# The output bias added to z while the own rows are projected, in a two-layer pair kernel on eight cores

### What is the reference?

```python
# layer 0
z_n = _layernorm(z, norm_g, norm_b)
a = _linear(z_n, Wa, ba) * sigmoid(_linear(z_n, Wga, bga))
b = _linear(z_n, Wb, bb) * sigmoid(_linear(z_n, Wgb, bgb))
x = einsum('bijd,bjkd->bikd', a, b)
x = _layernorm(x, normo_g, normo_b)
pair = z + _linear(x, Wo, bo) * sigmoid(_linear(z_n, Wgo, bgo))
# layer 1
left = pair @ W_left + b_left + pair @ W_eq + b_eq
right_sum = sum(pair @ W_right + b_right, axis=2, keepdims=True)
gate = sigmoid(pair @ W_gate + b_gate)
out = (left * right_sum * gate) @ W_out + b_out
return _layer_norm(out + pair, ln_scale, ln_bias)
```

### What does the change do?

The output bias b_out was added in the last stage by one product a row on TensorE, in which a selecting matrix multiplies a high and a low part of the bias, ahead of the row's three products with W_out into the same bank. Now VectorE adds it to z in the own rows' part of the first stage, once a group of 512 tokens; the sum is stored as scratch and the last stage loads it in place of z. As y then holds the bias too, what the weights make of the bias is taken from the bias columns of gate, left and right, once, at the start of the last stage. The diff, cut to its core:

```diff
@@ -114,13 +114,16 @@
     return dve.scalar_tensor_tensor(root, square, 9.0 / 16.0, root, ALU.add, ALU.mult)
 
 
-def bass_pair_layers(nc, z_all, z_rows, weights, columns, rows, out):
+def bass_pair_layers(nc, z_all, weights, columns, rows, out):
     def scratch(name, size):
         return nc.dram_tensor(name, (D, size + PAD), F32, kind="Internal").ap()[:, 0:size]
 
     b_dram = scratch("b_scratch", TOKENS)
 
-    gate0_dram = nc.dram_tensor("gate0_scratch", z_rows.shape, F32, kind="Internal").ap()
+    z_rows_shape = (TOKENS_OWN // (CT * P), P, CT, D)
+    gate0_dram = nc.dram_tensor("gate0_scratch", z_rows_shape, F32, kind="Internal").ap()
+
+    biased_z_dram = nc.dram_tensor("biased_z_scratch", z_rows_shape, F32, kind="Internal").ap()
 
     with ExitStack() as ctx:
...
@@ -144,7 +147,9 @@
         raw.update((n, raw["weights"][:, k]) for k, n in enumerate(WEIGHTS))
         for n in ("Wg", "Wr", "Wout"):
             const[n] = raw[n]
-        const["bg"] = raw["columns"][:, COLUMNS.index("bg"):COLUMNS.index("bg") + 1]
+        for n in ("bg", "bout"):
+            const[n + "_col"] = raw["columns"][:, COLUMNS.index(n):COLUMNS.index(n) + 1]
+        const["bg"] = const["bg_col"]
         at = 0
         for n, copies in ROWS:
...
@@ -215,6 +220,7 @@
         linear = [sb(f"linear{k}", [D, GROUP]) for k in range(linear_slots)]
 
         gated_b = [sb(f"gated_b{k}", [D, batch]) for k in range(BATCH_RING)]
+        biased_z = [sb(f"biased_z{k}", [P, GT, D]) for k in range(OWN_SLOTS)]
         warm = sb("warm", [P, 1])
         ps_zt = [ps(f"ps_zt{k}") for k in range(turned_ring)]
...
@@ -336,6 +345,7 @@
 
         banked = [ps_factors[:, k * tiles:(k + 1) * tiles] for k in range(3)]
         variance = banked[0]
+        bout_bank = ps_factors[:, GROUP - D:]
 
         def group_factors(g):
...
@@ -354,6 +364,7 @@
             def load(k):
                 done = LOAD_G * (k - LOAD_RING + 1)
                 wait_normed(sp, done)
+                wait(sp, z_biased, min(done, GROUPS_OWN))
                 sp.dma_start(z[k % LOAD_RING], z_all[k]).then_inc(z_loaded[k % LOAD_RING], 16)
 
...
@@ -373,6 +384,12 @@
                 tile = h * GT
                 sp.dma_start(gate0_dram[tile // CT][:, tile % CT:tile % CT + GT], own_gates[h % OWN_SLOTS][:, :, D:])\
                     .then_inc(gate0_stored[h % OWN_SLOTS], 16)
+
+            def store_biased_z(h):
+                sp.wait_ge(z_biased, h + 1)
+                tile = h * GT
+                sp.dma_start(biased_z_dram[tile // CT][:, tile % CT:tile % CT + GT], biased_z[h % OWN_SLOTS][:])\
+                    .then_inc(biased_z_stored[h % OWN_SLOTS], 16)
 
             def wait_stored(batches_before):
...
@@ -399,6 +416,7 @@
                         load(2 * n + k + LOAD_RING)
                     for h in range(BATCH_G * n + 2 * k, BATCH_G * n + 2 * k + 2):
                         if h < GROUPS_OWN:
+                            store_biased_z(h)
                             store_gate0(h)
                 if n == early_loads:
...
@@ -491,6 +510,13 @@
                     dve.tensor_tensor(at[:, u % LB, u // LB], own_bank(u)[:, 0:D], own_gates[h % OWN_SLOTS][:, u % GT, 0:D],
                                       ALU.mult).then_inc(own_gated, 1)
 
+            def bias_z(h):
+
+                wait(dve, biased_z_stored[h % OWN_SLOTS], 16 * (h // OWN_SLOTS))
+                dve.wait_ge(bout_banked, 1)
+                dve.tensor_tensor(biased_z[h % OWN_SLOTS][:], z_tiles(h),
+                                  bout_bank.unsqueeze(1).to_broadcast([P, GT, D]), ALU.add).then_inc(z_biased, 1)
+
             def prepare_own_b():
                 dve.wait_ge(weights_multiplied, len(bias_columns) + 1)
...
@@ -537,6 +563,7 @@
                     dve.wait_ge(rows_loaded, 16)
                     dve.wait_ge(weights_made, centred_b_made + 1)
                     dve.tensor_tensor(const["bo"][:], const["bo"][:], raw["bo_row"], ALU.add).then_inc(weights_made, 1)
+                    dve.tensor_copy(bout_bank, const["bout"][:, 0:D]).then_inc(bout_banked, 1)
 
             def factor_step_between(g, place):
...
@@ -579,6 +606,8 @@
                     if not by_pool(g - 1):
                         apply_gate(g - 1)
                     gate_own(g - 1)
+                if g < GROUPS_OWN:
+                    bias_z(g)
                 if g + LOW_AHEAD < groups:
                     low(g + LOW_AHEAD)
...
@@ -995,10 +1021,12 @@
         ln_scale = of_vector[:, 0:L]
         banked = [of_vector[:, L + k * FT:L + (k + 1) * FT] for k in range(3)]
         mean = of_vector[:, L + 3 * FT:L + 4 * FT]
+        bias_bank = ps_y[:, L:L + 3]
         sum_bank, square_bank = (bank[:, 0:LB * ROWS_OWN] for bank in (of_vector, ps_o[1]))
 
         z_loaded = [sem(f"fz_loaded{k}") for k in range(IN_RING)]
-        bout_made = sem("bout_made")
+        biases_turned = sem("biases_turned")
+        biases_made = sem("biases_made")
         gate0_loaded = [sem(f"fgate0_loaded{k}") for k in range(IN_RING)]
         stored = [sem(f"out_stored{k}") for k in range(CRING)]
...
@@ -1122,6 +1150,8 @@
 
             def transpose_y(n):
                 pe.wait_ge(y_ready, n + 1)
+                if n == 0:
+                    pe.wait_ge(biases_made, 3)
 
                 wait(pe, y_copied, n)
...
@@ -1162,11 +1192,9 @@
                 pe.wait_ge(w_out_ready, n + 1)
 
                 wait(pe, summed, n - 1)
-
-                pe.matmul(ps_o[n % 2][:, 0:L], select[:], bout_parts[:], start=True, stop=False)
                 for t in range(LB):
                     last = pe.matmul(ps_o[n % 2][:, t * D:(t + 1) * D], mixed[n % 2][:, t * P:(t + 1) * P],
-                                     w_out[n % 2][:], start=False, stop=t == LB - 1)
+                                     w_out[n % 2][:], start=True, stop=True)
                 last.then_inc(out_ready, 1)
 
...
@@ -1177,7 +1205,9 @@
             turn_x(0)
             turn_x(1)
             project_x(0)
-            pe.wait_ge(bout_made, 5)
+            for k, n in enumerate(("Wg", "Wle", "Wr")):
+                last = pe.matmul(bias_bank[:, k:k + 1], const[n][:], const["bout_col"], start=True, stop=True)
+            last.then_inc(biases_turned, 1)
             for r in range(steps):
                 step(r)
...
@@ -1203,6 +1233,8 @@
                 act.wait_ge(gate1_in_ready, n + 1)
 
                 wait(act, mixed_ready, n - 1)
+                if n == 0:
+                    act.wait_ge(biases_made, 3)
                 act.activation(gate1[n % 2][:], ps_g[:, 0:L], ACT.Sigmoid, bias=const["bg"][:, 0:1])\
                     .then_inc(gate1_ready, 1)
...
@@ -1383,6 +1415,12 @@
 
             x_factors(0, slice(0, FIRST_FACTORS))
             projection(0)
+            dve.wait_ge(biases_turned, 1)
+            for k, n in enumerate(("bg", "ble")):
+                dve.tensor_tensor(const[n][:, 0:1], const[n][:, 0:1], bias_bank[:, k:k + 1], ALU.subtract).then_inc(biases_made, 1)
+            dve.scalar_tensor_tensor(const["br"][:], bias_bank[:, 2:3], -float(L), const["br"][:], ALU.mult, ALU.add)\
+                .then_inc(biases_made, 1)
+            dve.wait_ge(biases_made, 3)
             for r in range(steps):
                 step(r)
...
@@ -1424,15 +1462,6 @@
                         part(row)
 
 
-            pool.memset(select_rows[:], 0.0).then_inc(bout_made, 1)
-            pool.tensor_copy(bout_parts[:], const["bout"][:]).then_inc(bout_made, 1)
-            pool.wait_ge(bout_made, 2)
-            for k in range(2):
-                pool.memset(select_rows[k * HALF:k * HALF + 1], 1.0)
-            pool.tensor_tensor(bout_parts[HALF:2 * HALF], const["bout"][HALF:2 * HALF],
-                               bout_parts[HALF:2 * HALF].bitcast(F32), ALU.subtract).then_inc(bout_made, 2)
-            pool.wait_ge(bout_made, 4)
-            pool.tensor_copy(select[:], select_rows[:]).then_inc(bout_made, 1)
             gate_projection(0)
             residual0(0)
...
```

More of the change, by code:

```diff
@@ L164, in bass_pair_layers, with project @@
             b_loaded = [shorter.enter_context(nc.semaphore(f"b_loaded{k}")) for k in range(B_RING)]
-            project(nc, z_all, b_dram, gate0_dram, {"weights": weights, "columns": columns, "rows": rows},
+            project(nc, z_all, b_dram, gate0_dram, biased_z_dram, {"weights": weights, "columns": columns, "rows": rows},
                     raw, const, rows_by_token, own_gates, incoming, b_loaded)
             triangle(nc, rows_by_token, incoming, b_loaded, b_dram, x_sum, square_sum, const["identity"],
-                     ((first_gate0, gate0_dram), (first_z, z_rows)))
-        finish(nc, z_rows, gate0_dram, rows_by_token, x_sum, square_sum, out, const, first_gate0, first_z)
+                     ((first_gate0, gate0_dram), (first_z, biased_z_dram)))
+        finish(nc, biased_z_dram, gate0_dram, rows_by_token, x_sum, square_sum, out, const, first_gate0, first_z)
 OWN, OF_B = ("Wa", "Wga", "Wgo"), ("Wb", "Wgb")
```

(15 more changed lines are left out.)

### Where does the old version spend its time?

One profiled execution on the slowest core, in us unless ns is written; L12 is line 12 of the kernel. 1 busy time (PEld: TensorE's weight loads), 2 busy tenths in 40 slices (PEclk: granted clock), 3 DMA queues, 4 the chain that ended last, 5 costly groups with the idle time before them and its releaser, 6 DMA issues. The chain is left out here.

```text
span 1068.6 us, 19621 instructions; the slowest of 8 cores (1062.0 to 1068.6 us)
## 1 busy us (share of the span) xinstructions
PE 995.2 (93%) x5530; PEld 773.1 (72%) x5530; DVE 760.1 (71%) x2099; ACT 787.7 (74%) x1699; POOL 725.6 (68%) x773
## 2 busy tenths in 40 slices
PE   7999999999999999999999969989887779999993
PEld 6899998888888888888888844444444458878782
DVE  7877777999999999999999732222222266878787
ACT  3688888999999999999999953222222225788886
POOL 4777756888888988888898842222222246678785
PEclk9999999999999999999999988888889999999997
DMA  8677877999999999999999869999999943165342
GB/s 262 193 206 186 212 206 206 285 289 275 298 290 282 288 271 308 286 289 280 282 300 290 247 206 326 340 327 340 331 332 335 332 143 119 60 178 176 138 161 118
DMA packets 75515, 266.90 MB, mean 250 GB/s; under 512 B 7057, under 2 KB 26002, under 8 KB 66322
## 3 DMA queue, kind: packets, MB, share of 16 engines
q1 hardware_dynamic: 75410, 265.65, 80.8%
HBM read 171.25 MB, written 94.37 MB: 249 GB/s over the span
## 5 line engine op out<-in xcount | busy, mean ns | idle before, releaser
L682 POOL TENSOR_TENSOR gated_b<-linear,gate 128x512 f32<-128x512 f32 x192 | 248.3, 1293 | 92.9 <-ACT linear L625 92.1
L478 DVE TENSOR_TENSOR zt_low<-ps_zt,zt_high 128x512 fp32r<-128x512 f32 x288 | 198.0, 687 | 53.0 <-ACT zt_high L613 52.9
L445 DVE BATCH_NORM_STATS2 stats<-incoming 128x6 f32<-128x256 f32 x576 | 224.8, 425 | 4.8 <-DMA incoming<-z_all 4.8
L665 POOL TENSOR_TENSOR zn<-incoming,rstd 128x384 f32<-128x384 f32 x252 | 205.1, 829 | 0.0
L920 PE MATMUL ps_x<-incoming,a_then_x 128*48 128x384 f32 x768 | 162.3, 562 | 38.0 <-DMA incoming<-b_scratch 37.5
L619 ACT ACTIVATE gate<-ps_gate,bgb_col 128x512 f32<-128x512 f32 x267 | 185.5, 695 | 7.8 <-PE ps_gate L740 3.3
L896 POOL TENSOR_TENSOR square_sum<-square_sum,x_square 128x384 f32<-128x384 f32 x64 | 64.5, 1008 | 164.8 <-ACT x_square L882 164.6
L613 ACT ACTIVATE zt_high<-ps_zt 128x512 fp32r<-128x512 f32 x288 | 174.7, 607 | 2.2 <-PE ps_zt L732 0.4
L732 PE MATMUL ps_zt<-identity,zn 128*128 128x128 f32 x1152 | 172.3, 272 | 1.5 <-POOL zn L676 1.5
L732 PEld LDWEIGHTS ps_zt<-identity,zn 128*128 128x128 f32 x1152 | 144.0, 141 | 38.0 <-POOL zn L676 1.7
L877 ACT ACTIVATE x_out<-ps_x 128x384 f32<-128x384 f32 x64 | 31.4, 491 | 168.7 <-PE ps_x L920 168.7
(11 more groups left out here) (173 smaller groups left out, 1972.3 us busy)
## 6 DMA issues: line engine op xcount, KB each, us to landing
incoming<-z_all SPq DMA_DIRECT2D x144, 512.0 KB, 9.2
b_scratch<-gated_b SPq DMA_DIRECT2D x71, 1024.0 KB, 6.8
incoming<-b_scratch SPq DMA_DIRECT2D x122, 576.0 KB, 13.8
gate_scratch<-own_gates SPq DMA_DIRECT2D x36, 256.0 KB, 3.8
fgate<-gate_scratch SPq DMA_DIRECT2D x11, 768.0 KB, 6.9
fz<-z_rows SPq DMA_DIRECT2D x11, 768.0 KB, 7.8
out<-result SPq DMA_DIRECT2D x11, 768.0 KB, 3.7
incoming<-b_scratch SPq DMA_DIRECT2D x6, 504.0 KB, 9.1
```

The costliest lines, as they stand in the source:

```text
L445: dve.bn_stats(stats[s % STATS_RING][:, ((g % STATS_G) * GT + t) // 2, :], z_tiles(g)[:, t:t + 2].rearrange("p t c -> p c t")).then_inc(me ...
L478: dve.tensor_tensor(zt_low[g % zt_ring][:], ps_zt[g % turned_ring][:], zt_high[g % zt_ring][:].bitcast(F32), ALU.subtract).then_inc(low_do ...
L665: pool.tensor_tensor(zn[g % zn_ring][:, NORM_ACT:GT], z_tiles(g)[:, NORM_ACT:GT], scale, ALU.mult)\
L682: pool.tensor_tensor(to, linear[of_pool(g) % linear_slots][:], gate[g % gate_slots][:], ALU.mult)\
```

### What were the times without the change?

| what | value |
|---|---|
| time, median of 2 | 1069.91 us (1069.76 to 1070.06) |
| profiled execution: time, span of its slowest core (core 7) | 1070.46 us, 1068.6 us |
| busy over the span | PE 93%, DVE 71%, ACT 74%, POOL 68% |
| 90 to 120 us (own rows), busy of 30 us | PE 30.00, DVE 22.20, ACT 24.48, POOL 23.40; DMA share 0.79, 211 GB/s |
| 120 to 150 us (own rows) | PE 30.00, DVE 21.83, ACT 25.06, POOL 20.26; DMA share 0.82, 207 GB/s |
| 180 to 210 us (other rows) | PE 30.00, DVE 27.82, ACT 29.68, POOL 26.40; DMA share 0.95, 276 GB/s |
| 900 to 930 us (last stage) | PE 30.00, DVE 23.22, ACT 21.72, POOL 18.60; DMA share 0.25, 87 GB/s |
| 990 to 1020 us (last stage) | PE 28.66, DVE 23.95, ACT 24.83, POOL 23.54; DMA share 0.44, 159 GB/s |
| chain of waits, the gate0 loads of the last stage on it | from 951.15, 966.41, 980.12 and 994.75 us, 5.93 to 6.59 us each |

### What was expected?

In the own rows TensorE has practically no idle time, so VectorE's waits for its store were to hold it back. Sum: 1069.9 before, plus 21 there, minus 6 in the last stage, 1085 us; range 1061 to 1108.

### Did it help?

The edit cost 0.94% of the run time.

The changed kernel takes 1081.34 us (median of 11; ten from 1077.3 to 1085.5, one 1179.3), where before took 1070.52 us (median of 10) beside it. The ratio is 1.0094 (95% interval 1.0078 to 1.0111): about 10 us slower, within 2%. The profiled execution took 1078.37 us, the one of before 1070.46 us. On the chips of the experiments most executions, of before too, had cores whose mean granted TensorE clock was some 0.955 and whose time was longer for it; there I read the cores without it.

The account below looks back on a forecast made before the run.

Parts of the forecast that it names:

- plus 21 in the own rows: Own rows' stage: VectorE's waits for its store reach TensorE in 18 pairs of groups, 18 to 27 us, say 21.
- minus 6 in the last stage: Last stage: 7 us saved by dropping the bias product, 1 us spent on corrections; net 6 us less.
- the order in which the sync engine issues: Own rows: load waits for two biased groups, store of h follows it, VectorE waits before h+2; 18 to 27 us.
- The size of one wait: Own rows: VectorE waits until 5.2 us after the bias, with 3.2 us free: 2 us too long.
- How much of it reaches TensorE: Own rows: 1.0 to 1.5 us of each VectorE wait reaches TensorE, in 18 pairs of groups.
- The add as work: Own rows: VectorE's new addition takes 0.69 us beside a group each 3.9 us; as work alone it fits.
- that only VectorE waits: Own rows: the wait priced was VectorE's, with two slots, for the store of h before biasing h+2; 2 us.
- 0.26 us a row: Last stage: the bias product holds TensorE for 0.26 us a row, 12 us over 48 rows.
- 28 rows: Last stage: only some 28 of 48 rows pay for the missing bias product, 7 us.
- the corrections of the bias columns: Start of the last stage: three corrections put 1 us on VectorE ahead of the second row.
- The rows on the chain of the gate0 loads: Last stage, 950 to 1005 us: waits run through gate0 loads and GpSimd, so these rows gain nothing.
- The strongest way to the other side: Own rows: small store lands in 3.2 us, nothing waits; last stage pays 7 us; 1063 us, no separate chance given.

### Why was the prediction right, and where steps of it missed?

The prediction was 1085 us (1061 to 1108 us), 15 us slower: plus 21 in the own rows, minus 6 in the last stage. Measured: 1081.3 us, 10.8 us slower. In the profiles the own rows lost 19.0 us, the second stage took 3.2 us less and the last stage 8.5 us less.

**What made it slower.** The main cause is the order in which the sync engine issues. Before each load into the ring of z tiles it now waits until both groups of the slot have their bias, and the stores of the first of them stand behind that load. In the pair of groups that was read, such a store went out 3.9 us after its data were ready. VectorE (two buffers) waits for the store of the biased z, and TensorE, which had hardly any idle time in this stage (30.00 us busy of 30 us from 90 to 120 us), waits for VectorE: the own rows end at 186.2 us in place of 167.2 us. This is shown by the kernel that issues the four stores of a pair ahead of the load, with the same add, bytes and buffers: its own rows end at 171.6 us, and its cores are 8.0 and 9.1 us faster than before in two runs, on other chips than the changed kernel's. The prediction named this order and priced it at 18 to 27 us; 19.0 us lies in it.

**The size of one wait.** Forecast was 2 us a pair, with 5.2 us from the end of the bias to the landing of the store. Measured on core 7: 32.3 us in 16 waits, 2.0 us each, and 5.4 us in the median from the end of a pair's second add to the next add (4.7 to 6.4 us). That it came so close is in part luck: the trace of before gave landing times of 4.0 us (a store) and 6.2 us (a load), and the 5.2 us between them was a judgement.

**How much of it reaches TensorE.** Forecast was 1.0 to 1.5 us of each wait, 18 times. Up to the end of the own rows TensorE stood idle 11.9 to 17.1 us longer than before, by core, which is some 0.9 us for each of 16 waits. On core 7 it was 15.2 us (19.1 against 3.9 us) of the 20.3 us by which its own rows ended later. Part of the rest is a lower clock after such waits, which the prediction did not have; by the granted clock it comes to some 4 us on core 7 and to between -1 and 4 us over the cores, an estimate from windows of 5 us.

**The add as work.** Forecast 0.69 us a group, harmless as work: it took 683 ns, and with the add kept but nothing stored the own rows end at 169.4 us, 1 us after the kernel without the add (168.4 us).

**A step that missed: that only VectorE waits.** The gate0 store is behind the load too, and ScalarE's two gate buffers wait for it (22.7 us in the changed kernel, 2.0 us before). A third buffer for the biased z removed every wait of VectorE for its store and the stage still ended at 178.9 us: 12 of 19 us stayed. With the gate0 store of a pair's first group alone moved ahead of the load, ScalarE's waits were gone and the stage ended at 190.5 us. The two waits run side by side; the one behind is seen only when the first is taken away. The prediction followed the new semaphore and not what else stands behind the load. The place behind the load is only half of this second path: with the load held back by the adds all the same, but no biased z stored, ScalarE waited 1.6 to 10.8 us and the stage ended at 169.4 us. It takes the late issue and the added stores together, as either of them alone costs little: 169.4 us with the late issue, 171.6 us with the added stores issued in time.

**The last stage: three terms off, in both directions.** Forecast was 0.26 us a row on 28 rows, 7 us, less 1 us for the corrections of the bias columns. (1) Where TensorE is the limit a row gained 0.18 us, not 0.26 us (7.16 to 6.80 us over two rows), and over all 48 rows the mean is 0.14 us. The distance of two starts was read as the cost of the first; but the product with W_out that now follows the transposes directly starts 0.32 us after them (930.99 to 931.31 us), where the bias product started 0.25 us after them, so part of the distance stays. Before, TensorE of core 7:

```profile
926.33 0.49 PE L1135 MATMUL ps_q<-identity,a_then_x 128*128 128x128 f32 x3
926.58 0.42 PE L1166 MATMUL ps_o<-bout_parts,select 128*128 128x384 f32 x1
```

(2) The rows on the chain of the gate0 loads gained too. The prediction held that where the chain of waits runs through these loads and GpSimd, TensorE's saving is lost. (Its 28 rows do not come out of its own window either: 950 to 1005 us are 15 rows at 3.6 us, which leaves 33, or 8.5 us.) The loads still stand on the chain, six times (from 963.96 to 1032.69 us), but 13.75 us apart, where they were 14.5 us apart (951.15 to 994.75 us, three steps). In the chain such a load follows a result of GpSimd, and these came sooner after one another; why was not isolated. From the first gate product of layer 1 to the last it took 161.2 us in place of 167.8 us. (3) The start was to cost 1 us and did not: from the end of the second stage to the first gate product it took 14.2 us in place of 16.0 us by the medians of the stage ends, and 14.7 in place of 15.7 us by the median of the cores' own differences. GpSimd's set-up of the selecting matrix and the bias parts, which goes, had held VectorE. Before, core 7, all engines' timeline:

```profile
866.75 0.18 DVE L1374 TENSOR_SCALAR x_var<-x_var 128x36 f32<-128x36 f32 x1
...
866.93 0.99 POOL L1432 TENSOR_TENSOR bout_parts<-raw_rows,bout_parts 32x384 fp32r<-32x384 f32 x1
866.97 0.99 DVE L1375 TENSOR_SCALAR x_var<-x_var 128x36 f32<-128x36 f32 x1
```

After, VectorE of core 7:

```profile
884.43 0.18 DVE L1406 TENSOR_SCALAR x_var<-x_var 128x36 f32<-128x36 f32 x1
884.65 0.18 DVE L1407 TENSOR_SCALAR x_var<-x_var 128x36 f32<-128x36 f32 x1
```

The same operation takes 0.99 us beside GpSimd's set-up and 0.18 us without it. It was 0.99 or 1.00 us on all eight cores before, and on cores 0 and 7 it stood on the chain of waits, so up to 0.8 us of the gain is from there. The rest stays open: later in the start two more such operations (128x108) took some 0.95 and 1.04 us beside other work of GpSimd on all eight cores before, and 0.23 us each on five of eight cores after. The kernel with the last stage alone changed, first stage as before, confirms the sign of the whole: its cores are 7.1 us faster. The forecast of minus 6 came near through errors that partly cancel.

**Not foreseen:** the second stage took 3.2 us less. No run isolates this. In the profiles of the other kernels, whose second stage is the same program, it took 229 to 238 us a core (before 231 to 233, changed kernel 228 to 232), so a difference of this size may need no cause in the change.

The strongest way to the other side was 1063 us: the small store lands in 3.2 us, nothing waits, and the last stage pays its 7 us. Its condition was not met, as the biased stores took 5.1 us to land. Its sum is near what a better order gives: with the stores issued first, cores at full clock come to 1061.8 and 1060.6 us where before has 1069.8 and 1069.7 us, though there the own rows still lose some 4 us and the last stage gains more than 7 us.

### What carries over to other kernels?

When a semaphore is added ahead of a DMA, read the issuing engine's whole program from there on: each DMA behind it is held back as well, also those of other buffers. The price is the time from the last producer to the landing, against the time until the buffer is needed again. Both can be estimated from the trace before, the landing only roughly: the gate0 stores took 4.0 us before and 5.2 us after the change. If the order of issue can be changed, let a store go out before the load that waits; here it gave back 14.6 of 19 us. And when one wait is removed, look at which wait stands beside it before counting the gain.

### What did the runs show of the hardware?

**A stretch of lower clock whose place decides its price.** In four of the six profiles on the chips of the experiments, pairs of cores had a granted clock of 0.81 for about 150 to 160 us, once. The kernel in which the add is kept and nothing is stored, windows of core 0, then of core 2 of the same execution (PE, PEld, DVE, ACT and POOL busy, PEclk, DMA share, GB/s):

```profile
60.00:120.00 60.00, 60.00 (x298) 55.66 (x297) 46.61 (x133) 43.49 (x90) 39.34 (x51) 0.81 0.59 187
```

```profile
60.00:120.00 60.00, 60.00 (x338) 55.66 (x337) 51.29 (x149) 48.61 (x102) 45.17 (x58) 1.00 0.66 198
```

Both are busy all the time, but at 0.81 of full speed 298 products start where 338 do, 12% fewer, and the own rows end at 185.8 us, not 168.8 us: 17 us. Where TensorE waits in this stage anyway it costs less: with the third buffer such cores end their own rows at 185.3 to 186.7 us, the others at 177.8 and 179.9 us. In the first chip's profiles the same stretch fell into the second stage, which waits for DMA (in the changed kernel on all cores, from some 663 to 824 us), and before it cost little: cores 0 and 2 of the kernel before, without and with it, have spans of 1064.6 and 1064.9 us. A mean clock of 0.955 in the list of cores thus does not tell the price; the stage does. Core 0's stretch begins between 40 and 60 us, a window in which TensorE is busy 18.76 of 20 us. The Trainium skill (TensorE: Matmul & The Clock Gate, Part 1) states a peak-current limit at 13/16 of the clock, 81.2%, which takes the whole die and holds while the load lasts. The level agrees with the 0.81 here. The rest does not: cores 0 and 1 had the stretch while cores 2 and 3 of the same die stood at 1.00, and on core 0 it was over by 220 us with TensorE as busy as before (20.00 of 20 us from 200 to 220 and from 220 to 240 us).

**Some of TensorE's waits cost it clock as well.** In the changed kernel the granted clock of core 7 was 0.94 in the mean over 90 to 120 us, and 1.00 over 120 to 150 us (same columns):

```profile
90.00:120.00 30.00, 25.88 (x136) 23.34 (x136) 20.08 (x58) 18.11 (x40) 18.70 (x25) 0.94 0.72 224
120.00:150.00 30.00, 26.52 (x145) 23.48 (x144) 20.71 (x59) 20.18 (x45) 18.84 (x24) 1.00 0.74 233
```

In windows of 20 us it is 0.91 three times between 60 and 160 us and 1.00 in the others. In windows of 1 us it is 0.50, the lower of its two levels (1.2 GHz), from 69 to 71 us and from 113 to 116 us, shortly after TensorE had done nothing from 65.2 to 67.0 us and from 110.9 to 113.2 us. After a like pause from 92.4 to 94.2 us it stayed at 1.00. In the kernel before it was 1.00 from 40 us to the end of the stage. What this adds to the 19 us was not measured by itself; it is part of them.

**GpSimd holds a small operation of VectorE.** A TENSOR_SCALAR of VectorE (128x36) grew from 0.18 to 0.99 us while GpSimd subtracted one tensor in SBUF from another. The Trainium skill (SBUF — State Buffer, SBUF: two separate sides) describes their shared port pair as a lock that one operation holds for its whole length; the rows agree, as VectorE's operation starts 0.04 us after GpSimd's (866.97 and 866.93 us) and ends 0.04 us after it (867.96 and 867.92 us).
